# A four-pass graph network: the sums of the fourth pass as dense products, the maxima along edges

**Profile.** The page is one execution under the profiler, slowest core; times in us unless marked ns, Lnnn a source line. Parts: engine busy times, 40 slices in busy tenths (PEclk is TensorE's granted clock), DMA queues, the critical chain, the costliest instruction groups (busy, mean ns, idle before and its releaser), DMA issues.

```text
span 5039.8 us, 64516 instructions
## 1 busy us (share of the span) xinstructions
PE 3607.4 (72%) x17056; PEld 1880.5 (37%) x17056; DVE 3946.7 (78%) x10796; ACT 2575.0 (51%) x6459; POOL 2822.9 (56%) x2909
## 2 busy tenths in 40 slices
PE   6999795888788478878856888886443333337799
PEld 3444344444444234444433444443211111114444
DVE  8999886898888679888876988888688888884211
ACT  5887603554455245445524545443577777773100
POOL 0000033777777677777767777776477777762000
PEclk9999897999899689989977999998776776678899
DMA  4444561344444234444433444443277777772566
GB/s 167 158 155 153 205 224 50 115 135 131 133 133 126 90 107 137 128 132 130 128 104 89 135 132 130 128 133 123 72 289 281 281 273 288 287 272 67 209 237 218
DMA packets 323830, 817.07 MB, mean 162 GB/s; under 512 B 80800, under 2 KB 239552, under 8 KB 308677
## 3 DMA queue, kind: packets, MB, share of 16 engines
q1 hardware_dynamic: 201244, 594.04, 31.2%
q0 software_dynamic: 92336, 200.10, 15.0%
q10 hardware_dynamic: 29944, 19.32, 1.5%
HBM read 350.23 MB, written 462.98 MB: 161 GB/s over the span
## 4 chain that ended last, share of the span: by engine, by line
POOL 31%; DVE 17%; issue 16%; PE 16%; DMA 5%; ACT 5%; SPq 3%; POOLq 0%; DVEq 0%; ACTq 0%
POOL big L701 29%; PE psT L1055 7%; DMA big<-table,src_win 3%; DVE big L1783 3%; DVE big L1699 2%; DVE big L1796 2%; SPq L517 2%; DVE big L1773 1%; PE psT L1197 1%; PE psY L1278 1%; SPq L518 1%; PE psY L1197 1%; DVE big L1723 1%; PE psS L1220 1%; POOL start_ad L669 1%
## 5 line engine op out<-in xcount | busy, mean ns | idle before, releaser
L701 POOL DMA_INDIRECT big<-table,src_win x2660 | 2560.5, 963 | 876.4 <-issue 776.3
L1783 DVE SCALAR_TENSOR_TENSOR big<-big,keep_win 128x132 f32<-128x132 f32 x2184 | 783.6, 359 | 77.8
L1220 PE MATMUL psS<-big,hT 128*128 128x384 bf16 x1400 | 350.2, 428 | 548.4 <-DVE hT L1708 548.4
L878 ACT ACTIVATE hT<-src_bc,node_c 128x640 bf16<-128x640 f16 x840 | 621.2, 814 | 145.8 <-PE psL L1197 82.0
L907 ACT ACTIVATE psH<-d_b 128x60 f32<-128x60 f32 x168 | 37.6, 224 | 1170.1 <-DVE d_b L1765 1170.1
L1197 PE MATMUL psT<-big 128*128 128x408 bf16 x1800 | 489.6, 337 | 53.3 <-DVE big L1699 53.3
L1197 PE MATMUL psY<-big 128*128 128x408 bf16 x1800 | 489.0, 337 | 0.0
L883 ACT ACTIVATE hT<-hT 128x3200 bf16<-128x3200 bf16 x168 | 482.2, 2870 | 5.3
L1197 PE MATMUL psT<-big,hT 128*128 128x408 bf16 x1200 | 371.3, 372 | 147.4 <-DVE big L1723 72.8
L1197 PE MATMUL psY<-big,hT 128*128 128x408 bf16 x1200 | 375.9, 377 | 106.2 <-DVE big L1723 66.2
L1220 PEld LDWEIGHTS psS<-big,hT 128*128 128x128 bf16 x1400 | 169.3, 124 | 729.3 <-issue 690.9
(11 more groups left out here) (369 smaller groups left out, 7389.3 us busy)
## 6 DMA issues: line engine op xcount, KB each, us to landing
rows<-big SPq DMA_DIRECT2D x112, 1792.0 KB
rows<-big SPq DMA_DIRECT2D x168, 952.0 KB
big<-A_d SPq DMA_DIRECT2D x17, 6400.0 KB, 19.1
A_d<-big SPq DMA_DIRECT2D x396, 200.0 KB, 1.9
big<-table,src_win POOLq DMA_INDIRECT x2660
big<-A_d SPq DMA_DIRECT2D x7, 1600.0 KB, 7.0
src_bc<-pe_src_d ACTq DMA_DIRECT2D x84, 128.0 KB
table<-big SPq DMA_DIRECT2D x15, 350.0 KB
```

The lines of the kernel that those rows point to most:

```text
L701: pool.indirect_dma_start(out=rows[:, k, 0:p.table_w], out_offset=None, in_=table, in_offset=bass.IndirectOffsetOnAxis(ap=src_win[:, s, k: ...
L878: ins = nc.scalar.activation(hot_of[t], src_bc[:, q % 2, :], ACT.Square, bias=node_c[:, t:t + 1], scale=-1.0)
L1220: ins = nc.tensor.matmul(psS[:, 0:3 * D].rearrange("p (c w) -> p c w", c=3), is_src[:, t, 0:P], table_s[:, t, :, 0:D], start=(n == 0), sto ...
L1783: v.scalar_tensor_tensor(state[:, k, 0:GATW], prev[k][:, 0:GATW], kw[:, 0, k:k + 1], rows[:, k, 0:GATW], ALU.mult, ALU.add).then_inc(chain ...
```

**Old kernel.**

- median of 3 runs: 5041.05 us (5041.02 to 5043.86)
- profiled execution: 5041.64 us, its span 5039.8 us
- PE busy, mean granted clock: 3607.4 us (72%), 0.859
- DVE busy: 3946.7 us (78%)
- ACT busy: 2575.0 us (51%)
- POOL busy: 2822.9 us (56%)
- chain that ended last: POOL 31%, DVE 17%, issue 16%, PE 16%, DMA 5%, ACT 5%

**Computes.**

```python
f = jnp.concatenate([node_feat[src], node_feat[dst]], axis=-1)
msg = f @ M_w.T + M_b
deg = segment_sum(ones, dst)
denom = jnp.maximum(deg, 1.0)[:, None]
mean = segment_sum(msg, dst) / denom
mx = where(deg > 0, segment_max(msg, dst), 0.0)
mn = where(deg > 0, segment_min(msg, dst), 0.0)
sq_mean = segment_sum(msg * msg, dst) / denom
std = sqrt(maximum(sq_mean - mean * mean, 0.0) + 1e-30)
h = concatenate([mean, mx, mn, std], axis=1)
h = concatenate([h, h * amp, h * att], axis=1)
h = concatenate([node_feat, h], axis=-1) @ U_w.T + U_b
# ... batch norm over the nodes, added to x
```

**Modification.** The sums of rows and of squares leave the edge walk. ScalarE squares the whole table once, and TensorE multiplies table and squares with the edge counts, one tile of 128 destination nodes at a time: half a tile follows each fetch of a pair (50 of the 56 pairs). The tile of `A_d` is loaded beside it, the sums are copied out, transposed, copied again and stored, and read back at the end. Along the edges only the two maxima are kept, one VectorE operation a step, and states are 256 wide in place of 512. In every second group TensorE fetches two of the seven steps, with one-hot matrices 256 wide in two buffers made two pairs ahead; one of them takes the place of `pick`, which is spilled to DRAM in pass two and read back at the end. ScalarE makes 6 tiles of one-hots in place of 9 and VectorE 19 in place of 16. `hbn` is spilled and read back as well. The fourth pass' loop on SyncE is unrolled. Some semaphores of the early stage are merged.

```diff
-HOT_S = 9
+HOT_S = 6
+FETCHED_ROWS = 2
...
-        self.state_w = {PNA: 4 * D, GAT: GATW + H}[kind]
+        self.state_w = {PNA: 2 * D, GAT: GATW + H}[kind]
-        self.group_updates = {GAT: 1, PNA: 2 * self.steps}[kind]
+        self.group_updates = {GAT: 1, PNA: self.steps}[kind]
...
-        return self.by_dma - s % 2
+        return self.by_dma - (FETCHED_ROWS if self.pairs else 1) * (s % 2)
...
 # SyncE
+                if p.number == 1:
+                    sp.wait_ge(pick_rdy, NBK)
+                    sp.dma_start(pick_d, pick[:]).then_inc(spilled, 16)
+                def load_tile(t):
+                    sp.dma_start(a_tile[t % 2], A_d[A_TILE * t:A_TILE * (t + 1), :, :].rearrange("b p q -> p b q")
+                                 ).then_inc(a_in[t % 2], 16)
...
+                    load_tile(0)
+                    sp.wait_ge(own_rdy, NT)
+                    sp.wait_ge(spilled, 16)
+                    sp.dma_start(by_tiles(own_d, 0, NT), hbn).then_inc(spilled, 16)
+                    sp.wait_ge(spilled, 32)
+                    load_tile(1)
...
+                        if p.pairs and s == 0 and 1 <= rnd < NT - 1:
+                            sp.wait_ge(dense_ps, NBK + rnd)
+                            load_tile(rnd + 1)
...
 # ScalarE
-                    if q:
-                        act.wait_ge(fetched, p.halves0 + q)
+                    if q >= 2:
+                        act.wait_ge(fetched, p.halves0 + q - 1)
...
-                            nc.scalar.activation(psR[k][:, 0:D], rows[:, k, :], ACT.Square)
-                            nc.scalar.copy(psR[k][:, D:2 * D], rows[:, k, :])
-                            nc.scalar.mul(psR[k][:, 2 * D:3 * D], rows[:, k, :], -1.0).then_inc(sq_rdy, 1)
+                            nc.scalar.copy(psA[n % len(psA)][:, 0:D], rows[:, k, :])
+                            nc.scalar.mul(psA[n % len(psA)][:, D:2 * D], rows[:, k, :], -1.0).then_inc(sq_rdy, 1)
...
                 if p.kind == PNA:
                     act.wait_ge(own_rdy, NT)
+                    act.wait_ge(spilled, 16)
+                    act.wait_ge(split_rdy, p.splits0 + 5)
+                    for b in range(NB):
+                        at = slice(BT * b, BT * (b + 1))
+                        ins = nc.scalar.activation(y_both[:, 0, at, :], y_both[:, 1, at, :], ACT.Square)
+                    ins.then_inc(mid_rdy, 1)
                     pair_hots(0)
+                    pair_hots(1)
...
 # TensorE
+                def tile_sums(m, h):
...
+                    for s in range(NT):
+                        ins = nc.tensor.matmul(psN[m % 2][:, h * D:(h + 1) * D].rearrange("f (b w) -> f b w", w=W),
+                                               y_both[:, h, s, :], a_tile[m % 2][:, :, W * s:W * s + W],
+                                               start=(s == 0), stop=(s == NT - 1))
...
-                        ins = nc.tensor.matmul(psS[:, 0:3 * D].rearrange("p (c w) -> p c w", c=3), is_src[:, t, 0:P],
-                                               table_s[:, t, :, 0:D], start=(n == 0), stop=(n == NT - 1))
+                        for i in range(FETCHED_ROWS):
+                            ins = nc.tensor.matmul(psP[i][:, 0:3 * D].rearrange("p (c w) -> p c w", c=3),
+                                                   is_src[q % 2][:, t, i * P:(i + 1) * P],
+                                                   table_s[:, t, :, 0:D], start=(n == 0), stop=(n == NT - 1))
                     ins.then_inc(fetched, 1)
+                    if q < 2 * NT:
+                        tile_sums(q // 2, q % 2)
+                    if q % 2 and 3 <= q < 2 * NT + 3:
+                        turn_sums((q - 3) // 2)
...
 # VectorE
-                            v.scalar_tensor_tensor(state[:, k, 0:2 * D], prev[k][:, 0:2 * D], kw[:, 0, k:k + 1],
-                                                   psR[k][:, 0:2 * D], ALU.mult, ALU.add).then_inc(updated, 1)
-                            v.scalar_tensor_tensor(state[:, k, 2 * D:4 * D], prev[k][:, 2 * D:4 * D], kw[:, 1, k:k + 1],
-                                                   psR[k][:, D:3 * D], ALU.min, ALU.max).then_inc(updated, 1)
+                            v.scalar_tensor_tensor(state[:, k, :], prev[k], kw[:, 1, k:k + 1], psA[n % len(psA)][:, 0:2 * D],
+                                                   ALU.min, ALU.max).then_inc(updated, 1)
```

More of the change, by code:

```diff
@@ L129, in build @@
     GMAX = max(NT * (2 * TW + D), max(SLOTS * p.steps * p.step_w for p in passes))
-    RMAX = max(ROWS_SLOTS * p.steps * p.state_w for p in passes)
+    rows_w = [ROWS_SLOTS * p.steps * p.state_w for p in passes]
+    A_TILE = P // W
+    RMAX = max(max(rows_w), rows_w[-1] + A_TILE * QW)
     with ExitStack() as ctx:
@@ L144, in build @@
         rows_d = {w: nc.dram_tensor(f"rows{w}", (EP, w), F32).ap() for w in {p.state_w for p in passes}}
+        sums_d = nc.dram_tensor("sums_d", (NN, 2 * D), F32).ap()
+        own_d = nc.dram_tensor("own_d", (NN, D), F32).ap()
+        pick_d = nc.dram_tensor("pick_d", (P, NN), F32).ap()
         feats_d = nc.dram_tensor("feats_d", (4 * P, FEATS, (GJ - 1) * P), F16).ap()
@@ L228, in build @@
         psC = [psY[0], psY[1], psL, psZ]
-        psR = [psT[0], psT[1], psY[0], psY[1], psL, psZ, psH]
+        psA = [psT[0], psT[1], psY[0], psY[1]]
+        psP = [psH, psS]
+        psN = [psL, psZ]
         psF = [psT[0], psT[1], psY[0], psY[1], psL, psZ, psS]
@@ L333, in build @@
             hot_of[t] = hot_b[:, n, :] if n < 10 else hot_c[:, n - 10, :]
-        is_src = hT[:].rearrange("f t n -> f (t n)").bitcast(BF16).rearrange("p (t e) -> p t e", t=NT)
+        is_src = [a.bitcast(BF16).rearrange("p (t e) -> p t e", t=NT)
+                  for a in (pick[:], hT[:].rearrange("f t n -> f (t n)"))]
         def gathered_rows(p, s):
@@ L347, in ytab @@
         def ytab(p):
-            at = YP if p.kind == PNA else 0
+            at = YP + NT * D if p.kind == PNA else 0
             return ring[:, at:at + NT * p.table_w].rearrange("p (t w) -> p t w", w=p.table_w)
         def rest_of(p):
-            at = YP + NT * D if p.kind == PNA else NT * (TW + D)
+            at = YP if p.kind == PNA else NT * (TW + D)
             return ring[:, at:at + NT * p.table_w].rearrange("p (t w) -> p t w", w=p.table_w)
+        y_both = ring[:, YP:YP + 2 * NT * D].rearrange("p (a t d) -> p a t d", a=2, d=D)
+        sums_f, sums_s = ([a[:].rearrange("p a w -> p (a w)")[:, z * 2 * D:(z + 1) * 2 * D] for z in range(2)] for a in (lane_x, lane_s))
         aggT = ring[:, NT * 4 * D:NT * 4 * D + 8 * P].rearrange("p (a w) -> p a w", a=2)
@@ L361, in ends @@
         def ends(p):
-            at = GMAX if p.kind == GAT else 0
-            return ring[:, at:at + NT * p.state_w].rearrange("p (t w) -> p t w", w=p.state_w)
+            at, w = (GMAX, p.state_w) if p.kind == GAT else (0, 4 * D)
+            return ring[:, at:at + NT * w].rearrange("p (t w) -> p t w", w=w)
         assert NT * (GATW + H) <= RMAX
@@ L372, in build, with blocks_in, tiles_in, dense_done @@
         hbn = side[:, 0:NT * D].rearrange("p (t w) -> p t w", w=D)
+        A_AT = GMAX + rows_w[-1]
+        def blocks_in(z):
+            return (NBK + z) // 2
+        def tiles_in(m, z):
+            return (NT + 1 - z) // 2 if m else 0
+        def dense_done(m, n):
+            return n + NT if m else n
+        a_tile = [a.rearrange("p (b q) -> p b q", q=QW) for a in (ring[:, A_AT:A_AT + A_TILE * QW], side[:, 0:A_TILE * QW])]
+        assert A_TILE * QW <= SIDE_W and A_AT + A_TILE * QW <= SIDE
         cleared, side_cleared = sem("cleared"), sem("side_cleared")
@@ L427, in build @@
         sq_rdy = sem("sq_rdy")
+        spilled, returned = sem("spilled"), sem("returned")
+        sum_out = [sem(f"sum_out{z}") for z in range(2)]
+        sums_in = [sem(f"sums_in{z}") for z in range(2)]
         rows_out = [sem(f"rows_out{r}") for r in range(ROWS_SLOTS)]
@@ L573, in store @@
                                      state_rows(p, s % ROWS_SLOTS)).then_inc(rows_out[s % ROWS_SLOTS], 16)
-                        if p.pairs and s % 2 and not final:
+                        if p.pairs and s % 2 == 0 and not final:
+                            sp.wait_ge(is_src_rdy, p.halves0 + 2 * rnd + s // 2 + 1)
+                            sp.wait_ge(is_src_v_rdy, p.halves0 + 2 * rnd + s // 2 + 1)
                             broadcast_pair(rnd + 1, s // 2)
-                with sp.Fori(0, p.rounds - 1, 1) as rnd:
-                    store(rnd)
@@ L580, in _ @@
-                store(p.rounds - 1, final=True)
-            sp.wait_ge(aggT_ps, NT)
+                        if final and p.pairs and s == 0:
+                            sp.wait_ge(fetched, p.halves0 + p.groups // 2 - 1)
+                            sp.dma_start(pick[:], pick_d).then_inc(returned, 16)
+                        if p.pairs and s == 0 and 1 <= rnd < NT - 1:
+                            sp.wait_ge(dense_ps, NBK + rnd)
+                            load_tile(rnd + 1)
```

(117 more changed lines are left out.)

54 lines of the change are left out of this document (27 added, 27 removed).

**Outcome.** The edit saved 1.3% of the run time.

| | before | after |
|---|---|---|
| median | 5041.03 us (4 runs) | 4971.56 us (4967.27 to 4977.49, 4 runs) |
| ratio to before | | 0.9866, 95% interval 0.9855 to 0.9878 |
| profiled execution, its span | 5041.64, 5039.8 us | 4977.49, 4975.7 us |
| PE busy, granted clock | 3607.4 us, 0.859 | 4016.0 us, 0.906 |
| DVE, ACT, POOL busy | 3946.7, 2575.0, 2822.9 us | 3777.7, 2452.5, 2774.1 us |

What follows compares the result with a forecast made beforehand. GpSimd's successive indirect gathers were taken to bound the fourth pass: 5041 - 70 (gathers) - 15 (end) + 13 (start) gives 4969, plus 3 for TensorE's lateness 4972 us, 8 in 10 between 4948 and 5004.

Steps and rivals of the forecast that it cites:

- 56 x 1.25 = 70 us go from the bounding engine: Fourth pass: GpSimd issues one gather less in each of 56 pairs, at 1.25 us each, saving 70 us.
- TensorE's new work, about 14.4 us a pair, fits under GpSimd's 15.0, since it is granted the full clock when almost always busy: Fourth pass loop: fetches 8.1 us, dense product 5.75 us and transposes stay just under GpSimd's time per pair at full clock.
- the strongest way to a slower time: Fourth pass: TensorE stays at 0.70 clock, 20.6 us a pair, 220 us more, about 5260 us; slower given 0.05.
- for TensorE's lateness: Fourth pass loop: TensorE a few per cent slower becomes the bound; 0 to 20 us allowed, 3 us taken.
- the start loses 13 us: 8 for squares and one-hots ahead of ScalarE's index write, 5 for a first fetch at a low clock: Start of fourth pass: five squares and more, wider one-hots delay GpSimd's indices about 8 us, a slow first fetch some 5.
- the end gives back 15 us: End of fourth pass: half the updates, half the bytes and one node operation less give back about 15 us.

**Why the prediction was right.**

**The main cause.** The kernel went from 5041.03 to 4971.56 us because GpSimd, which bounds the fourth pass, issues 672 gathers in place of 728, one less in each of 56 pairs of groups (28 rounds of two pairs). Each takes 1.25 us from start to start, with small differences that are told below. With TensorE fetching one row of 14 again and everything else of the change kept, the kernel took 5035.24 us, where before took 5044.96 us on the same chip: all else of the change together, lighter updates and halved stores with it, is worth 0.2% net, the 56 gathers the rest of the 1.3%.

**The step "56 x 1.25 = 70 us go from the bounding engine".** Right. In the 27 rounds behind the first, 54 gathers less make 67.5 us; the trace shows 61.0 us. The missing 6.5 us are the next point but one.

**The step "TensorE's new work, about 14.4 us a pair, fits under GpSimd's 15.0, since it is granted the full clock when almost always busy".** Right, and close: 14.0 of 15.1 us, granted clock 0.99, where this stage had 0.70 before while TensorE was busy some 39 of 100 us. With every dense sum computed twice TensorE was busy without a pause at 1.00, a pair took 19.4 us and the kernel 5192.93 us (one execution). So the strongest way to a slower time, TensorE left at 0.70, did not come: the clock rose with the load.

**The allowance of 3 us "for TensorE's lateness".** Under-sized, and for another reason: 6.5 us were needed in the profiled execution. TensorE has 1 us to spare in a pair. The tile loads are not the reason either: with 23 of the 25 left out a round took 30.30 us in place of 30.25. In the trace from 3700 to 4400 us, a gather's start-to-start time is 1.248 us when no one-hot operation of VectorE overlaps it and 1.282 us when one does (372 and 183 cases after the change; 183 x 0.034 is 6.2 us in this stretch); with one-hots 128 wide in place of 256 and one fetched row it was 1.251 and 1.259 us, before the change 1.248 and 1.256 us. So the missing time lies in the gathers that overlap VectorE's one-hots. The Trainium skill has a rule for this in "SBUF — State Buffer", section "Who interferes with whom": VectorE in a two-port mode, which `tensor_scalar` can enter, and GpSimd exclude each other at a shared pair of ports, and a VectorE operation with two SBUF inputs holds up a GpSimd operation that reads SBUF. The traces agree in part: in the loop gathers took 1.01 and 1.07 us under one-hots in place of 0.94, and at the end of the pass a gather issued during a `tensor_tensor` of 2.14 us took 2.30 us. Width alone doesn't explain it. In the same stretch gathers under one-hots 256 wide followed at 1.307 us in the changed kernel with one buffer (40 cases) and at 1.310 us with the sums computed twice (36 cases), but on the old edge walk with two fetched rows and one buffer at 1.253 us (104 cases), beside 1.251 us for the others; there a set of 19 one-hots took 4.01 us (median of 32), beside 3.87 us in the changed kernel (median of 40), so VectorE seems to have been the one to wait. Why it is the gather in one kernel and the one-hots in the other stays open; no run took the one-hots away.

**The step "the start loses 13 us: 8 for squares and one-hots ahead of ScalarE's index write, 5 for a first fetch at a low clock".** Half right. The prediction took the 51.4 us that GpSimd stood before for this wait; the trace shows 45.95 of them in front of the pass's first gather and 5.45 us in front of the fourteenth, and only the latter lie behind the one-hots. The 8 us don't depend on it. The first round took 6.1 us more although two gathers, 2.5 us, had left it: 8.5 us of standing, the 8 us expected. The 5 us did not come. The first fetch did begin at the low level of the clock (0.32 us a matmul, then 0.16 us), but it was done while GpSimd, late itself, still had free buffers to fill.

**The step "the end gives back 15 us".** Over-sized: 9.7 us. From the last gather to the first gather of segment ends it gave 3.6 us. ScalarE waited for the rows of the last two groups until 0.9 us after the last gather was issued, so the halved updates couldn't begin earlier; before, it had them 0.6 us ahead of the last gather (issued at 4524.93 us):

```profile
4524.32 0.28 ACT L928 ACTIVATE psT<-big 128x128 f32<-128x128 f32 x1 [5.03 <-DMA big<-table,src_win]
```

From there the gathers of segment ends began 5.0 us earlier than before, of which 1.5 us went to the later landing. The node stage and the rest gave 6.1 us. VectorE lost one operation a tile there, but ScalarE's four operations a tile and one a block stayed and filled it: 7.2 us for each block of five tiles, where a block took 8.0 to 9.7 us before.

**The sum.** -70 + 3 + 13 - 15 was -69 us, and the medians differ by 69.5 us. The parts of the profiled execution are -67.5 - 2.5 for gathers, +6.5 for their slower pace, +8.5 and +0.5 at the start and -9.7 at the end: -64.1 us. So the sum misses the profiled execution by 5 us: the loss at the start was over-sized by 4 us, the gain at the end by 5 us, and the loss by a slower pace under-sized by 3.5 us. That the medians match it to half a microsecond is luck; that the main term held is not.

**What the prediction didn't say.** It named fewer gathers as the gain and took the rest as side effects. Parts of the rest let the gain through. On the old edge walk two fetched rows took 5285.2 us with one buffer of one-hots (a pair needs one-hots, fetch, reduce and odd group one after another, 20.5 us; VectorE waits 4.55 us for each fetch) and 5167.13 us with two buffers, though both issue the same 672 gathers. The changed kernel with a single buffer took 5136.37 us. So the second buffer is a condition of the gain. With two fetched rows a pair, GpSimd stayed the bound only where there were two buffers and the sums were off the edge walk. What of the sums' move it takes was not separated: on the old walk with two buffers ScalarE also stood 5.4 us a pair until it had the indices that SyncE broadcasts behind stores of 1.8 MB, and these stores are halved in the changed kernel. Without that wait VectorE's 15.9 us a pair would still bound it, an estimate from its busy time: rounds of 31.8 us in place of 30.25, some 42 of the 70 us lost.

**What to carry to other kernels.**

Price the bounding engine's operations from start to start, multiply by how many go, and then check every other engine, a pair at a time, against the new and shorter period, at the clock that its new load will be granted. Check chains as well as loads: an engine with time to spare on average still sets the pace when a single buffer puts its work and its consumer's in one loop; here that cost 5.7 us a round. A part that saves next to nothing by itself (0.2% here) can be what makes the saving possible, so parts of a change should be judged together and not added up.

**What the runs showed of the hardware.**

The granted clock of TensorE was higher the busier it was in the same stage of seven traces, as means over 400 to 800 us: 0.70 where it was busy 39% of the time (before), 0.75 at 48%, 0.78 at 55%, 0.85 at 71%, 0.95 at 83%, 0.99 at 93% (after) and 1.00 at 100%. An indirect gather of 128 rows of 512 bytes is issued every 1.25 us, and neither 23 tile loads of 1.6 MB less nor half the stored bytes changed that. In the changed kernel the gathers that one-hot operations of VectorE overlap follow 0.03 us later each; on the old edge walk, under one-hots of the same width, they followed at 1.253 us beside 1.251.
